# Four PSUM banks for the attention scores from step 10 of row 0 on, in a two-layer graph kernel

## The chip, the cores and the metric

One core of a Trainium2 chip runs the kernel. The metric is the device time of one execution in microseconds (us), the median of the runs shown. The engines have their usual names: TensorE (PE in the rows; PEld is its weight load), VectorE (DVE), ScalarE (ACT), GpSimd (POOL) and SyncE (SP), which issues the transfers.

## The reference

Input are x (8192 x 64), a 0/1 matrix adj (8192 x 8192, f32) and small weights. Two graph layers follow each other, each with a layer norm over the sum with its input:

```
h, q, k = lorentz_linear(x, W), lorentz_linear(h, Wq), lorentz_linear(h, Wk)
att     = adj * sigmoid((2 + 2 * qm @ k.T) / att_scale + att_bias)     # 8192 x 8192
support = att @ h ;  layer 0 = support / norm(support) ;  x1 = layernorm(x + layer 0)
h_neigh = (adj @ x1 + x1) / degree
layer 1 = relu([x1, h_neigh] @ W1 + b1), normalised ;  out = layernorm(x1 + layer 1)
```

`lorentz_linear` is a linear map whose row is rescaled: a sigmoid of column 0, a sum of squares of the rest, and a square root.

## The kernel before

adj is cut into 16 x 16 squares of 512 x 512. One *step* s works on one square: row s // 16, and a column that starts on the diagonal and wraps. A square has four *tiles* t of 128 neighbours each. For each tile of a step:

- *score* (`score`, L290 to L300): four f16 matmuls of 512 columns, two with `q1` (L295) and two with the swapped `q2` (L298), into one PSUM bank.
- *sigmoid* (`attention` on ScalarE, L538), in the same bank.
- *product* (`product` on VectorE, L644): the bank times the square of adj in the ring, into `prod[s % 2]` in SBUF; it counts up `prod_ready[t]`.

The *support* of a step (L349, eight matmuls of 512 columns) takes the four products into the bank `acc_sup`, summed over the sixteen steps of a row. TensorE does the support of step s - 1 during step s. The product of step s waits for the support of step s - 2, as the product buffer is double.

Steps 0 to 15 are row 0, and beside them h, q and k of all squares are made. `linear_h`, `turn_h` and `rows_h` make h, eight squares of 1024 rows, in banks 5 and 2 (one in bank 0); the last copy out of a bank (`rows_h(7)`) is made by ScalarE in step 8 and counts `h_rows_ready` up to 8. For q and k of square j the work goes round the engines: `linear_qk(j)` on TensorE (L328, banks 6 and 7), `square_qk` on ScalarE (L560, L561), `ratio_qk` on VectorE (seven small instructions, L699 to L705), the power `factor_qk` on GpSimd (L907), `scale_qk` on VectorE (L715, L716, L718), the high halves `high` on ScalarE (L568), the low halves `low` on GpSimd (L914), the turning `turn_qk` on TensorE (L339, eight transposes into bank 3), and the *stack* on ScalarE (L573, L574), from which scores read. Each engine has a written order, and runs it strictly. In step s of row 0 (until the last squares are through):

- TensorE: scores 0, 1; support s - 1; scores 2, 3; `turn_qk(s + 2)`; `linear_qk(s + 5)`; `turn_h` and `linear_h` in even steps.
- ScalarE: sigmoids 0, 1; `square_qk(s + 4)`; sigmoids 2, 3; stack s + 2; high halves s + 3; `rows_h`.
- VectorE: products 0, 1; `scale_qk(s + 3)`; products 2, 3; `ratio_qk(s + 4)`.
- GpSimd: low halves s + 2; power s + 4.

In row 0 the scores have only banks 0 and 1, for t even and odd. So scores 2 and 3 of a step wait for its own products 0 and 1, and the next step's scores 0 and 1 for products 2 and 3.

From step 16 on (`scores`, L280) each tile has a bank of its own (0 to 3), the support stands behind all four scores, and the matmuls of the second layer (L361 and L374) come in between. adj is read into a ring of ten squares of 1 MB; SP fills a slot again as soon as its square is used up. At the end come the last second-layer sums and the normalisations.

Of the kernel before, what the change touches and what calls it, by code (L numbers as in the profile page):

```python
# [16 lines left out]
NB = N // S  # L17
# [4 lines left out]
NCH = NT // CH  # L22
FULL = 32768.0
EPS = 1e-5
(ES, ESQ, ESK, ATT_BIAS, ATT_SCALE) = range(5)


FOLD_AT, SAVE_AT, RELEASE, TURN_AT, LIN_AT = 1, 2, 8, 9, 11

# [5 lines left out]
def row_of(s):  # L35
    return s // NB


def column_of(s):
    return (s // NB + s % NB) % NB  # L40
# [40 lines left out]
def two_layers(nc, adj_sq, x_nat, x_t, w_t, wqk_t, w1_rows, scalars, out):  # L81
    ctx = ExitStack()
    with ctx:
# [3 lines left out]
        def sem(name):  # L87
            return ctx.enter_context(nc.semaphore(name))

        def pb(name, shape, dt=F32):  # L90
            return ctx.enter_context(nc.psum_tensor(name, shape, dt))
# [20 lines left out]
        bank = [pb(f"bank{i}", [P, 512]) for i in range(8)]  # L112
        sc = bank[0:4]
# [11 lines left out]
        m = {n: sem(n) for n in names}  # L125
        scores_ready = [sem(f"scores_ready{t}") for t in range(T)]
        att_ready = [sem(f"att_ready{t}") for t in range(T)]
        prod_ready = [sem(f"prod_ready{t}") for t in range(T)]
# [52 lines left out]

        def score_bank(s, t):

            return sc[t % 2] if s < NB else sc[t]


        z_rows = h
# [91 lines left out]
        def _(pe):  # L279
            def scores(s):  # L280
                if s % NB == 0:
                    pe.wait_ge(m["q2_ready"], row_of(s) + 1)
                for t in range(T):
                    if s >= 1:
                        pe.wait_ge(prod_ready[t], s)
                    if s == NB and t < 2:
                        pe.wait_ge(prod_ready[t + 2], s)
                    score(s, t)

            def score(s, t):  # L290
                i, j = row_of(s), column_of(s)
                c = j * S + t * P
                to = score_bank(s, t)
                for o in (0, D):
                    pe.matmul(to[o:o + D, :], kst[:, c + o:c + o + D], q1[:, i * S:(i + 1) * S],  # L295
                              start=True, stop=False)
                for o in (0, D):
                    mm = pe.matmul(to[o:o + D, :], kst[:, c + o:c + o + D], q2[:, i % 2, :],  # L298
                                   start=False, stop=True)
                mm.then_inc(scores_ready[t], 1)  # L300

            def linear_h(n):
                if n == 1:
                    pe.wait_ge(m["x_next"], 16)
                if n == 2:
                    pe.wait_ge(m["x_loaded"], 16)
                if h_before[n] is not None:
                    pe.wait_ge(m["h_rows_ready"], h_before[n] + 1)
                for t in range(CH):
                    c = (n * CH + t) * P  # L310
                    mm = pe.matmul(h_bank[n][:, t * D:(t + 1) * D], xt[:, c:c + P], w_sb, start=True, stop=True)  # L311
                mm.then_inc(m["lin_h_ready"], 1)

            def turn_h(n):
                pe.wait_ge(m["h_ready"], n + 1)
                for i in range(CH // 2):
                    t = n * CH + 2 * i
                    mm = pe.transpose(h_bank[n][:, i * P:(i + 1) * P],
                                      h[:, t:t + 2, :].rearrange("p t d -> p (t d)"), ident[:, :])
                mm.then_inc(m["h_t_ready"], 1)  # L320

            def linear_qk(j):
                pe.wait_ge(m["h_rows_ready"], j // 2 + 1)
                if j >= 2:
                    pe.wait_ge(m["qk_ready"], j - 1)
                for t in range(T):
                    c = (j % 2 * T + t) * P
                    mm = pe.matmul(bank[6 + j % 2][:, t * P:(t + 1) * P], ht[:, c:c + P], wqk_sb,  # L328
                                   start=True, stop=True)
                mm.then_inc(m["lin_qk_ready"], 1)  # L330

            def turn_qk(j):
                pe.wait_ge(m["hi_ready"], j + 1)
                pe.wait_ge(m["lo_ready"], j + 1)
                if j >= 1:
                    pe.wait_ge(m["stacks_a"], j)
                for t in range(T):
                    for c, st in enumerate((st_q, st_k)):
                        mm = pe.transpose(st[:, t * P:(t + 1) * P], parts16[j % 2][:, t, c, :, :]  # L339
                                          .rearrange("p c d -> p (c d)"), ident16[:, :])  # L340
                mm.then_inc(m["stack_t_ready"], 1)

            def support(s):
                i, j, k = row_of(s), column_of(s), s % NB
                if k == 0 and i >= 1:
                    pe.wait_ge(m["sup_t_ready"], i)
                for t in range(T):
                    o = D * (t % 2)
                    mm = pe.matmul(acc_sup[o:o + D, :], h[:, j * T + t, :], prod[s % 2][:, t, :],  # L349
                                   start=k == 0 and t < 2, stop=k == NB - 1 and t >= 2)  # L350
                mm.then_inc(m["support_done"], 1)
# [78 lines left out]
            for s in range(NB):  # L430
                pe.wait_ge(m["stacks_a"], s + 1)
                if s == 0:
                    pe.wait_ge(m["q2_ready"], 1)
                for t in (0, 1):
                    if s >= 1:
                        pe.wait_ge(prod_ready[t + 2], s)
                    score(s, t)
                if s >= 1:
                    support(s - 1)
                for t in (2, 3):  # L440
                    pe.wait_ge(prod_ready[t - 2], s + 1)
                    score(s, t)
                if s + 2 < NB:
                    turn_qk(s + 2)
                if s + 5 < NB:
                    linear_qk(s + 5)
                if s % 2 == 0 and s // 2 + 3 < NCH:
                    turn_h(s // 2 + 3)
                if s % 2 == 0 and s // 2 + 4 < NCH:
                    linear_h(s // 2 + 4)  # L450
            for s in range(NB, STEPS):
                scores(s)
                support(s - 1)
                if is_lower(s - 1):
                    neighbours(s - 1)
                for n in range(AGAIN_BEFORE[s], AGAIN_BEFORE[s + 1]):
                    again(n)
                i, k = row_of(s) - 1, s % NB
                if i >= 0 and k == FOLD_AT:
                    fold_support(i)  # L460
                if i >= 0 and k == TURN_AT:
                    turn_x1(i)
                if i >= 0 and k == LIN_AT:
                    self_linear(i)
# [21 lines left out]
        def _(act):  # L486
# [47 lines left out]
            def attention(s, tiles=range(T)):  # L534
                for t in tiles:
                    act.wait_ge(scores_ready[t], s + 1)
                    of = score_bank(s, t)
                    act.activation(of[:, :], of[:, :], ACT.Sigmoid, bias=cst[:, 6:7],  # L538
                                   scale=cst[:, 5:6]).then_inc(att_ready[t], 1)
# [89 lines left out]
        def _(dve):  # L629
# [7 lines left out]
            def product(s, tiles=range(T)):  # L637
                n = PLACE["step", s]
                if s >= 2:
                    dve.wait_ge(m["support_done"], s - 1)  # L640
                dve.wait_ge(slot_landed[slot(n)], landed(n))
                for t in tiles:
                    dve.wait_ge(att_ready[t], s + 1)
                    dve.tensor_tensor(prod[s % 2][:, t, :], score_bank(s, t)[:, :], ring[:, slot(n), t, :], ALU.mult)\  # L644
                        .then_inc(prod_ready[t], 1)
# [362 lines left out]
```

## Time and profile before

| | us |
|---|---|
| median of 3 runs | 1508.72 (1507.1 to 1510.07) |
| the profiled execution, its own time | 1505.33 |
| its span | 1503.5 |
| mean granted clock of TensorE | 0.987 of 2.4 GHz |
| steps 0 to 15 (row 0) end, step 16 begins | 153.99 |
| busy over the span: TensorE, VectorE, ScalarE, GpSimd | 1452.8, 888.2, 844.9, 307.1 |

All times in the rows are counted from the start of the span. A busy TensorE isn't the same as a TensorE at its peak; matmuls overlap, so a duration is longer than the distance from one start to the next. How long a stretch takes is read from the starts.

### The profile page before, as it was taken

The numbers are of one execution on the slowest core, as the hardware profiler recorded it, in microseconds if no ns is written. First come the engines' busy times: TensorE is split into PE (matmuls) and PEld (weight loads), VectorE is DVE, ScalarE is ACT, GpSimd is POOL, SyncE is SP. The second block draws the span as 40 slices with busy tenths as digits, with TensorE's granted clock in tenths as the row PEclk, the third lists the DMA queues.
The fourth block names the chain that finished last, engine by engine and source line by source line (L and its number), as shares of the span: only waits on it lengthen the run. The fifth ranks groups of instructions, "written<-read, shape, count | busy, mean of one in ns | idle before, by whom it ended". The sixth has DMA issues, their size and how long they took to land.

```text
span 1503.5 us, 23859 instructions
## 1 busy us (share of the span) xinstructions
PE 1452.8 (97%) x9056; PEld 620.5 (41%) x9056; DVE 888.2 (59%) x1640; ACT 844.9 (56%) x1538; POOL 307.1 (20%) x680
## 2 busy tenths in 40 slices
PE   7897999999999999999999999999999999999994
PEld 6553444444444434344433434333333333333342
DVE  5777777666665656565564646445555454444377
ACT  3767777766665656565554545444444443444267
POOL 4433303213030303030110303003020030030357
PEclk9979999999999999999999999999999999999997
DMA  9434788779786968686876878677777777877881
GB/s 316 147 112 168 256 296 323 264 272 336 258 336 234 360 250 341 255 330 258 318 285 263 329 287 344 239 294 311 284 309 279 289 311 281 311 290 288 328 357 43
DMA packets 61848, 419.16 MB, mean 279 GB/s; under 512 B 7074, under 2 KB 11363, under 8 KB 11493
## 3 DMA queue, kind: packets, MB, share of 16 engines
q1 hardware_dynamic: 61734, 417.64, 73.1%
q8 instruction: 71, 1.16, 0.3%
q14 instruction: 43, 0.35, 0.1%
HBM read 415.52 MB, written 2.10 MB: 278 GB/s over the span
## 4 chain that ended last, share of the span: by engine, by line
PE 87%; issue 6%; DVE 4%; POOL 2%; ACT 1%; DMA 0%; POOLq 0%; SPq 0%; DVEq 0%; ACTq 0%
PE bank L349 28%; PE bank L295 14%; PE bank L374 14%; PE bank L298 14%; PE bank L361 14%; PE bank L383 1%; POOL one_and_x L914 1%; DVE h L755 1%; PE bank L397 1%; POOL degree L901 1%; DVE neighbour_t L727 0%; POOL relu_sums L907 0%; PE bank L391 0%; DVE q_row_swapped L764 0%; DVE x_of_row L765 0%
## 5 line engine op out<-in xcount | busy, mean ns | idle before, releaser
L538 ACT ACTIVATE bank<-bank,score_constants 128x512 f32<-128x512 f32 x1024 | 707.9, 749 | 564.3 <-PE bank L298 563.8
L644 DVE TENSOR_TENSOR product<-bank,adjacency_ring 128x512 f32<-128x512 f32 x1024 | 664.4, 689 | 292.4 <-ACT bank L538 291.6
L349 PE MATMUL bank<-product,h 128*64 128x512 f32 x2048 | 484.4, 594 | 0.0
L295 PE MATMUL bank<-q_stack,k_stack 128*64 128x512 f16 x2048 | 395.4, 382 | 8.0 <-DVE product L644 8.0
L298 PE MATMUL bank<-q_row_swapped,k_stack 128*64 128x512 f16 x2048 | 393.9, 381 | 0.0
L727 DVE TENSOR_TENSOR neighbour_t<-bank,neighbour_t 128x512 f32<-128x512 f32 x136 | 94.0, 691 | 283.5 <-PE bank L374 283.5
L374 PE MATMUL bank<-adjacency_ring,one_and_x 128*64 128x512 f32 x1088 | 255.1, 593 | 0.0
L361 PE MATMUL bank<-adjacency_ring,one_and_x 128*64 128x512 f32 x960 | 225.9, 592 | 0.0
L349 PEld LDWEIGHTS bank<-product,h 128*64 128x64 f32 x2048 | 144.6, 138 | 195.2 <-issue 150.3
L858 POOL TENSOR_TENSOR work_a<-support_nat 128x256 f32<-128x256 f32 x16 | 9.8, 614 | 1006.9 <-ACT support_nat L497 1006.9
L295 PEld LDWEIGHTS bank<-q_stack,k_stack 128*64 128x64 f16 x2048 | 116.5, 110 | 162.1 <-issue 65.1
L298 PEld LDWEIGHTS bank<-q_row_swapped,k_stack 128*64 128x64 f16 x2048 | 116.8, 110 | 139.2 <-issue 64.2
L374 PEld LDWEIGHTS bank<-adjacency_ring,one_and_x 128*64 128x64 f32 x1088 | 75.3, 137 | 148.7 <-issue 147.6
L361 PEld LDWEIGHTS bank<-adjacency_ring,one_and_x 128*64 128x64 f32 x960 | 67.4, 137 | 138.6 <-issue 138.6
L907 POOL TENSOR_TENSOR relu_sums<-relu_sums,plus_half 128x8 f32<-128x8 f32 x16 | 26.3, 1644 | 45.9 <-DVE relu_sums L705 45.9
L311 PE MATMUL bank<-w_folded,neighbour_t 65*128 65x64 f32 x128 | 24.9, 381 | 5.6 <-DMA w_folded<-wqk_t 5.6
L410 PE MATMUL bank<-w_folded,neighbour_t 128*128 128x65 f32 x128 | 19.4, 299 | 8.6 <-DVE neighbour_t L727 8.6
L311 PEld LDWEIGHTS bank<-w_folded,neighbour_t 65*128 65x128 f32 x128 | 24.8, 297 | 5.6 <-DMA w_folded<-wqk_t 5.6
L328 PE MATMUL bank<-w_folded,one_and_x 65*128 65x128 f32 x128 | 23.0, 338 | 3.0 <-DVE one_and_x L718 1.7
L845 POOL TENSOR_TENSOR work_a<-work_a 128x128 f32<-128x128 f32 (+4 forms) x80 | 23.4, 293 | 11.8 <-issue 0.6
L410 PEld LDWEIGHTS bank<-w_folded,neighbour_t 128*128 128x128 f32 x128 | 17.1, 208 | 20.9 <-DVE neighbour_t L727 18.4
L845 POOL TENSOR_TENSOR work_b<-work_b 128x128 f32<-128x128 f32 (+4 forms) x80 | 23.3, 291 | 11.4 <-issue 0.2
(115 smaller groups left out, 668.0 us busy)
## 6 DMA issues: line engine op xcount, KB each, us to landing
adjacency_ring<-adj_sq SPq DMA_DIRECT2D x392, 1024.0 KB, 6.9
x_of_row<-x_nat SPq DMA_DIRECT2D x16, 128.0 KB, 4.5
x<-product SPq DMA_DIRECT2D x16, 128.0 KB, 1.7
neighbour_t<-x_t SPq DMA_DIRECT2D x1, 1560.0 KB
neighbour_t<-x_t SPq DMA_DIRECT2D x2, 260.0 KB
w_rows_sb<-w_rows SPq DMA_DIRECT2D x1, 193.0 KB, 12.9
w_folded<-wqk_t SPq DMA_DIRECT2D x1, 32.5 KB
w_folded<-w_t SPq DMA_DIRECT2D x1, 16.2 KB
```

Of the source, the lines that this page charges most:

```text
L295: pe.matmul(to[o:o + D, :], kst[:, c + o:c + o + D], q1[:, i * S:(i + 1) * S], start=True, stop=False)
L298: mm = pe.matmul(to[o:o + D, :], kst[:, c + o:c + o + D], q2[:, i % 2, :], start=False, stop=True)
L311: mm = pe.matmul(h_bank[n][:, t * D:(t + 1) * D], xt[:, c:c + P], w_sb, start=True, stop=True)
L349: mm = pe.matmul(acc_sup[o:o + D, :], h[:, j * T + t, :], prod[s % 2][:, t, :], start=k == 0 and t < 2, stop=k == NB - 1 and t >= 2)
L361: mm = pe.matmul(acc_nb[o:o + D, :], with_one(j * T + t), ring[:, n, t, :], start=j == 0 and t < 2, stop=j == i - 1 and t >= 2)
L374: mm = pe.matmul(again_acc(n)[o:o + D, :], with_one(j * T + t), ring[:, slot(at), t, :], start=t < 2, stop=t >= 2)
L410: mm = pe.matmul(z_of(i)[:, t, :], nb_t[:, i, t * P:(t + 1) * P], w_lin[:, 2 * D:3 * D + 1], start=True, stop=True)
L538: act.activation(of[:, :], of[:, :], ACT.Sigmoid, bias=cst[:, 6:7], scale=cst[:, 5:6]).then_inc(att_ready[t], 1)
L644: dve.tensor_tensor(prod[s % 2][:, t, :], score_bank(s, t)[:, :], ring[:, slot(n), t, :], ALU.mult)\
L727: dve.tensor_tensor(nb_t[:, i, :], again_acc(n)[:, :], nb_t[:, i, :], ALU.add)\
L845: then(pool.tensor_tensor(dst, buf[:, :, 0:w], buf[:, :, w:2 * w], ALU.add))
L907: pool.tensor_tensor(fqk[j % 2], vqk[j % 2], phalf[:, 0:2 * T].rearrange("p (t c) -> p t c", c=2), ALU.pow)\
```

## The change

From step `FOUR` = 10 on, row 0's scores take the banks 0, 1, 2 and 5, one for each tile. The first use of banks 2 and 5 waits for the last of h's copies. A score then waits for the product of its own tile of the step before (in step 10 tiles 0 and 1 still wait for products 2 and 3 of step 9, which used their banks). The support of step s - 1 moves from between the pairs of scores to behind all four. At step 16 the extra wait of tiles 0 and 1 is dropped. ScalarE's and VectorE's order stays as it is; they take the bank from `score_bank`.

```
+FOUR = 10
...
-            return sc[t % 2] if s < NB else sc[t]
+            if s < FOUR:
+                return sc[t % 2]
+            return sc[t] if s >= NB else bank[(0, 1, 2, 5)[t]]
...
                 for t in range(T):
                     if s >= 1:
                         pe.wait_ge(prod_ready[t], s)
-                    if s == NB and t < 2:
-                        pe.wait_ge(prod_ready[t + 2], s)
                     score(s, t)
...
                 for t in (0, 1):
                     if s >= 1:
-                        pe.wait_ge(prod_ready[t + 2], s)
+                        pe.wait_ge(prod_ready[t + 2 if s <= FOUR else t], s)
                     score(s, t)
-                if s >= 1:
+                if s >= 1 and s < FOUR:
                     support(s - 1)
                 for t in (2, 3):
-                    pe.wait_ge(prod_ready[t - 2], s + 1)
+                    if s < FOUR:
+                        pe.wait_ge(prod_ready[t - 2], s + 1)
+                    elif s == FOUR:
+                        pe.wait_ge(m["h_rows_ready"], NCH)
+                    else:
+                        pe.wait_ge(prod_ready[t], s)
                     score(s, t)
+                if s >= FOUR:
+                    support(s - 1)
```

## Rows read from the trace of the kernel before

**Rows 1.** The page: busy times; the sigmoid's group (busy, mean ns).
```profile
PE 1452.8 (97%) x9056; PEld 620.5 (41%) x9056; DVE 888.2 (59%) x1640; ACT 844.9 (56%) x1538; POOL 307.1 (20%) x680
...
L538 ACT ACTIVATE bank<-bank,score_constants 128x512 f32<-128x512 f32 x1024 | 707.9, 749 | 564.3 <-PE bank L298 563.8
```
**Rows 2.** Windows of steps 10, 12, 13, 14, 16, under their heading.
```profile
core 0: us, PE busy (x) PEld busy (x) DVE busy (x) ACT busy (x) POOL busy (x), PEclk, DMA share, GB/s
119.79:126.31 6.52, 5.31 (x42) 2.80 (x42) 5.79 (x15) 5.03 (x10) 2.75 (x2) 1.00 0.42 161
...
132.36:138.87 6.51, 4.63 (x33) 1.62 (x33) 5.79 (x15) 4.34 (x8) 2.75 (x2) 1.00 0.45 161
138.87:143.91 5.04, 4.26 (x33) 1.77 (x33) 2.58 (x5) 3.82 (x7) 1.15 (x1) 1.00 0.55 211
143.91:148.95 5.04, 3.71 (x25) 1.32 (x26) 2.58 (x5) 3.50 (x6) 1.13 (x3) 1.00 0.57 208
...
153.99:157.59 3.60, 3.60 (x24) 1.68 (x26) 2.51 (x5) 2.76 (x4) 0.00 (x0) 1.00 0.59 184
```
**Rows 3.** TensorE's waits, 119.8 to 154, then to 1440: total, times, longest.
```profile
PE bank L295 <- DVE product L644: 5.1, 5, 1.3
...
PE bank L295 <- DVE product L644: 1.3, 1, 1.3
```
**Rows 4.** Timeline (start, duration) of VectorE, steps 12 and 13.
```profile
134.42 1.29 DVE L644 TENSOR_TENSOR product<-bank,adjacency_ring 128x512 f32<-128x512 f32 x2
136.22 1.10 DVE L715 TENSOR_TENSOR relu_sums<-relu_sums 128x8 f32<-128x8 f32 x1 [0.52 <-POOL relu_sums L907]
...
138.04 1.28 DVE L644 TENSOR_TENSOR product<-bank,adjacency_ring 128x512 f32<-128x512 f32 x2
140.43 1.29 DVE L644 TENSOR_TENSOR product<-bank,adjacency_ring 128x512 f32<-128x512 f32 x2 [1.11 <-ACT bank L538]
143.07 1.29 DVE L644 TENSOR_TENSOR product<-bank,adjacency_ring 128x512 f32<-128x512 f32 x2 [1.35 <-ACT bank L538]
```
**Rows 5.** Timeline of GpSimd: power 15, low halves 14 and 15.
```profile
134.56 1.64 POOL L907 TENSOR_TENSOR relu_sums<-relu_sums,plus_half 128x8 f32<-128x8 f32 x1 [3.75 <-DVE relu_sums L705]
136.16 1.15 POOL L914 TENSOR_TENSOR one_and_x<-one_and_x 128x512 f16<-128x512 f32 x1
139.73 1.15 POOL L914 TENSOR_TENSOR one_and_x<-one_and_x 128x512 f16<-128x512 f32 x1 [2.43 <-ACT one_and_x L568]
```
**Rows 6.** Timeline of ScalarE: stack 14, sigmoids 13; stack 15, sigmoids 14.
```profile
138.05 0.60 ACT L573 ACTIVATE k_stack<-bank 128x512 f16<-128x512 f16 x1 [0.80 <-PE bank L339]
...
139.54 1.42 ACT L538 ACTIVATE bank<-bank,score_constants 128x512 f32<-128x512 f32 x2
...
143.53 0.59 ACT L573 ACTIVATE k_stack<-bank 128x512 f16<-128x512 f16 x1
...
144.57 1.42 ACT L538 ACTIVATE bank<-bank,score_constants 128x512 f32<-128x512 f32 x2
```
**Rows 7.** Timeline of TensorE: turning 14, step 13; support 15, step 17.
```profile
137.41 0.61 PE L339 MATMUL bank<-ident,one_and_x 128*128 128x128 f16 x8 [1.02 <-issue]
138.87 0.41 PE L295 MATMUL bank<-q_stack,k_stack 128*64 128x512 f16 x2 [0.85 <-DVE product L644]
...
155.88 1.91 PE L349 MATMUL bank<-product,h 128*64 128x512 f32 x8
157.59 0.41 PE L295 MATMUL bank<-q_stack,k_stack 128*64 128x512 f16 x2
...
159.32 1.91 PE L349 MATMUL bank<-product,h 128*64 128x512 f32 x8
```
**Rows 8.** Windows of the clock's two falls; a support in the second.
```profile
75.90:82.70 6.80, 6.80 (x34) 5.12 (x33) 2.89 (x10) 3.04 (x6) 2.75 (x2) 0.51 0.41 154
...
92.90:103.20 10.30, 10.30 (x44) 6.70 (x44) 5.82 (x19) 4.71 (x10) 2.75 (x2) 0.51 0.29 103
...
99.64 3.62 PE L349 MATMUL bank<-product,h 128*64 128x512 f32 x8
```

## The prediction, made before the result was known

> **What bounds the kernel now.** I read the page's engine table first: TensorE is busy for 97% of the span, VectorE for 59%, ScalarE for 56% [rows 1]. Then the windows by step over the end of row 0 [rows 2]. A step of row 1 (the window from 153.99) takes 3.60 us and TensorE is busy in all of it. Steps 10 and 12 take 6.5 us each with VectorE busy for 5.79 of them (step 11 is alike), and steps 13, 14 and 15 take 5.04 us each with no engine full: 4.26 at most for TensorE, 2.58 for VectorE (step 15 repeats step 14's row). The table of waits says the same thing by cause: between 119.8 and 154 us TensorE waits 5.1 us for products, and from 154 to 1440 us only 1.3 us in all [rows 3]. So what is saved before step 16 starts (153.99) is passed on to the end whole, because from there TensorE has no slack to swallow it; and before that there are two different stretches, which the change must meet differently.
>
> **Steps 10 to 12: the bound is VectorE with GpSimd, and the change doesn't touch it.** The timeline of VectorE shows products, queries' scaling, products, ratios in one unbroken row [rows 4]: two products at 134.42 (1.29 us); a wait until GpSimd's power for square 15 is done; the scaling from 136.22 until 138.04; two products from 138.04 to 139.33. GpSimd's power runs 134.56 to 136.20 and its low halves for square 14 from 136.16 to 137.31 [rows 5]. None of those products waits for ScalarE. Four banks give VectorE its scores earlier, which it can't use. On TensorE, step 12 becomes:
> - step 12's scores on tiles 0 and 1 need only products 0 and 1 of step 11, so they start right behind square 13's turning, at about 131.4 instead of 132.36;
> - the support of step 11 then ends at about 135.15;
> - the turning of square 14 still stands in TensorE's order ahead of step 13's scores and waits for GpSimd's low halves (137.31): it stays at 137.41 [rows 7].
> So until 138.04 VectorE's and GpSimd's times are those of before. Gain of the change in steps 10 to 12: 0.
>
> **Offsets, all at 2.4 GHz.** Score's start to its sigmoid: 0.66 (143.91 in rows 2 to 144.57 in rows 6). Sigmoid's start to its product's: 0.89 (139.54 to 140.43, rows 6 and 4). Product's start to TensorE's next matmul: 0.84 (143.07 to 143.91, rows 4 and 2). Four scores: 1.73, so 0.43 each; a support: 1.71 (157.59 to 159.32, and 155.88 to 157.59, rows 7). ScalarE's step from tile to tile: 0.67 (two in 1.42, one alone 0.75, rows 6 and 1). A stack (two copies and the way to the next sigmoid): 1.04 (143.53 to 144.57, rows 6). A turning: about 0.5 to 0.6 (rows 7).
>
> **Step 13.** Before, its second pair of scores waited for products 0 and 1 of the same step, and products 2 and 3 came at 143.07, 2.64 us behind the first pair [rows 4]. After: scores 0 and 1 at 137.95, behind the turning; 2 and 3 when VectorE's products 2 and 3 of step 12 (138.04, 138.68) are done, 138.88 and 139.52. ScalarE is the last here: stack 14, from 138.05, and the high halves behind it keep it until 139.54 [rows 6], as before. Sigmoids 139.54, 140.21, 140.88, 141.55 (end 142.3); products 140.43, 141.10, 141.77, 142.44. Support of step 12: 139.95 to 141.67. The turning of square 15 (low halves ready 139.73 + 1.15 = 140.88, rows 5) 141.67 to 142.2, before at 142.51.
>
> **Step 14.** Scores 142.2 to 143.92 (product 3 of step 13 allows the last at 143.28). ScalarE: stack 15 from 142.3, sigmoids from 143.35 (1.22 us earlier than before's 144.57), products from 144.24. Support of step 13 to 145.64.
>
> **Step 15.** Scores from 145.64 instead of 148.95: gain 3.31. The last one waits for product 3 of step 14 (146.25 + 0.84 = 147.09) and costs 0.16. Support of step 14: 147.52 to 149.24.
>
> **Step 16** starts at 149.24 instead of 153.99: 4.75. Before, its scores also waited a little for step 15's last products (3.60 instead of 1.73 + 1.71 = 3.44, rows 2 and 7); all four products are done now (sigmoids 146.30 to 149.1, last product's release 150.03, needed at 150.53): 0.16. **Sum: 4.9 us.** As a check, what TensorE can't go below for steps 14 and 15 is 2 x 3.44 against 2 x 5.04, 3.2 us; the other 1.7 come from step 13.
>
> **What the change adds.** No matmul, no instruction on another engine. Waits: on TensorE's scores 2 and 3 one is exchanged for another, and step 16 loses two; I take them at 0 and bound them by +-0.1. The support comes behind four scores, so what waits for it is later: VectorE's product of step s + 1 needs the support of step s - 1. The closest case is step 16: support of step 14 done 149.24, product wanted 150.8, 1.5 us of cover. The wait on h's rows at step 10 is for a copy of step 8, long done. Loads: SP issues three squares 1 to 4.9 us earlier; they are for steps 23 to 25, and the windows show DMA at 0.42 to 0.59 of its engines in this stretch [rows 2]: 0.
>
> The sum is against the profiled execution's 1505.33 us (span 1503.5); the median of the three runs is 1508.72. I take 4.9 off the latter: **1503.8 us**. What can be told from no change is 0.2%, 3.0 us.
>
> **Rivals.**
> *The clock falls (gain mostly eaten).* In the changed order TensorE has nothing from 135.15 until 137.95 except eight transposes, 2.8 us, where before it had 1.02 + 0.61 + 0.85 = 2.48 [rows 7]. The granted clock has fallen twice in row 0, to 1.2 GHz, for 6.8 and 10.2 us [rows 8], each time after some scores, an idle stretch, eight transposes and narrow matmuls. In step 12 of before, with the gap of 2.48, it stayed at 2.4 GHz [rows 2]. At the lower level a support has 3.62 instead of 1.91 us [rows 8, 7], so every us there costs half a us once TensorE is the bound. With the shorter fall from about 138: 6.8 / 2 = 3.4, less about 0.2 that ScalarE hides; the gain is 1.7 and the time 1507.0. Against it: what follows is dense, wide matmuls, so the clock may come back sooner (a fall half as long, 3.4 us, would leave 4.9 - 1.7 = 3.2, 1505.5).
> The Trainium skill ("TensorE: Matmul & The Clock Gate", "A second HAM failure mode: psum-queue depth-cycling") says that cycling through PSUM banks with micro-idles between groups of matmuls makes the clock oscillate between its two levels; by that rule this rival's chance would grow, and the fall would be found in the gap named above. The same steps of the kernel before, with more and shorter idles, show 1.00 in every row of rows 2, against it.
> *Slower.* The clock falls in both idle stretches, that ahead of the turning of square 13 (129.75 to 131.4) and that ahead of square 14's, and stays down as long as both falls of before together, 17.1 us: 8.5 lost, 4.9 gained, +3.6: 1512.3. It decides from 9.8 us of the lower level on. Only the longer of the two falls exceeds that, and there narrow matmuls followed; here none do.
> *Little gain, the order doesn't pay.* If ScalarE, held by stacks, or a later turning made steps 13 and 14 wait as before, only step 15's and 16's own part would be left: 1.6 + 0.16 = 1.8, 1506.9. Against it: ScalarE is busy for 3.8 of 5.04 us in step 13 and 3.5 in step 14 [rows 2].
> *More.* VectorE's gap of 0.52 for GpSimd [rows 4], one in each of steps 10 to 12, goes: up to 1.6 more, 1502.2. Nothing in the change moves it.
>
> **Chances.** Forecast (gain 3.9 to 5.9) 0.58; one fall of the clock 0.19 (a third of it, the short fall, still above 3.0 us); little gain 0.10; more 0.05; slower 0.05; no change at all 0.03. Faster by over 0.2%: 0.58 + 0.05 + 0.07 = 0.70; within: 0.25; slower 0.05. Range 1502.0 to 1507.5: it holds forecast, more, and most of the two weak cases.
>
> **What would show it.** Right: steps 10 to 12 as long as before on VectorE, the turning of square 14 still 17.6 us behind step 10's first score; VectorE's four products of step 13 in one row, 0.67 apart; steps 14 and 15 about 3.4 us on TensorE without a wait for a product; step 16 starts 29.4 us behind step 10's start instead of 34.2. Wrong: steps from 16 on longer than before, or a granted clock under 1.00 after step 12; a time above 1505.8 with that clock at 1.00 would refute the sum itself.

## The result, and the profile after

The changed kernel is faster. Its seven executions have a median of 1499.58 us (1497.43 to 1502.36), seven of the kernel before, with the prediction's three among them, 1507.10 (1505.31 to 1510.07). The ratio is estimated at 0.9954 with a 95% interval of 0.9938 to 0.9970, that is 6.9 us less (4.5 to 9.3); the medians are 7.5 us apart. Forecast were 4.9 us less and a time of 1503.8, with a range from 1502.0 to 1507.5. The direction came as forecast and 4.9 lies in the interval of the saving, but the time lies below the range. The profiled execution took 1502.36 us with a span of 1500.6, only 2.9 us less than the span of before.

The windows by step of the changed kernel (start and end, length, then busy time and number of instructions of TensorE, its weight load, VectorE, ScalarE and GpSimd, the granted clock, the DMA share and GB/s), steps 10 to 17:

```profile
core 0: us, PE busy (x) PEld busy (x) DVE busy (x) ACT busy (x) POOL busy (x), PEclk, DMA share, GB/s
120.45:126.96 6.51, 5.31 (x42) 2.82 (x42) 5.78 (x15) 4.92 (x10) 2.75 (x2) 1.00 0.44 161
126.96:132.08 5.12, 4.17 (x33) 1.84 (x33) 4.39 (x11) 3.64 (x7) 2.75 (x2) 1.00 0.56 206
132.08:138.82 6.74, 4.53 (x35) 1.85 (x34) 6.01 (x17) 4.25 (x7) 2.75 (x2) 0.96 0.44 156
138.82:144.33 5.51, 5.51 (x33) 2.24 (x32) 3.72 (x6) 4.25 (x7) 1.16 (x1) 0.74 0.51 193
144.33:147.80 3.47, 3.47 (x27) 1.50 (x26) 1.45 (x3) 3.36 (x6) 1.13 (x3) 1.00 0.77 271
147.80:151.24 3.44, 3.44 (x26) 1.47 (x24) 2.99 (x5) 3.13 (x5) 0.00 (x0) 1.00 0.36 117
151.24:154.69 3.45, 3.45 (x27) 1.48 (x25) 2.63 (x6) 2.76 (x4) 0.00 (x0) 1.00 1.03 354
```

These answer to [rows 2]. Steps 10 to 12 together take 18.37 us against 19.08 before, but only because TensorE's step 13 starts earlier; what VectorE does in them has not moved (below). Steps 14 and 15 have gone from 5.04 to 3.47 and 3.44, step 16 from 3.60 to 3.45. From step 10's start to step 16's there are 30.79 us instead of 34.20. Step 13 is the odd one: 5.51 us, longer than before's 5.04, TensorE busy in all of it, and its clock at 0.74.

The timeline of TensorE in the changed kernel shows why (start, duration, the count of instructions merged, and in brackets the idle time before them):

```profile
133.96 1.88 PE L351 MATMUL bank<-product,h 128*64 128x512 f32 x8
138.05 0.84 PE L341 MATMUL bank<-ident,one_and_x 128*128 128x128 f16 x8 [2.21 <-issue]
138.82 0.64 PE L297 MATMUL bank<-q_stack,k_stack 128*64 128x512 f16 x2
...
141.97 1.88 PE L351 MATMUL bank<-product,h 128*64 128x512 f32 x8
143.78 0.62 PE L341 MATMUL bank<-ident,one_and_x 128*128 128x128 f16 x8
144.33 0.41 PE L297 MATMUL bank<-q_stack,k_stack 128*64 128x512 f16 x2
```

Behind the support at 133.96 there is nothing but the eight transposes until 138.82, and with them the clock falls: a pair of score matmuls has 0.64 us instead of 0.41. A window shows the level:

```profile
138.30:141.70 3.40, 3.40 (x21) 1.56 (x20) 2.06 (x5) 2.78 (x5) 1.10 (x1) 0.50 0.13 19
```

So the profiled execution met the first rival, at the place named for it, though for 3.4 us and not for 6.8. On VectorE, where [rows 4] showed two pairs of products in step 13 and two waits, there is now one block, with one wait each in steps 13, 14 and 15:

```profile
135.06 1.29 DVE L653 TENSOR_TENSOR product<-bank,adjacency_ring 128x512 f32<-128x512 f32 x2
136.87 1.10 DVE L724 TENSOR_TENSOR relu_sums<-relu_sums 128x8 f32<-128x8 f32 x1 [0.52 <-POOL relu_sums L916]
...
138.68 1.28 DVE L653 TENSOR_TENSOR product<-bank,adjacency_ring 128x512 f32<-128x512 f32 x2
141.30 2.63 DVE L653 TENSOR_TENSOR product<-bank,adjacency_ring 128x512 f32<-128x512 f32 x4 [1.34 <-ACT bank L547]
146.30 2.63 DVE L653 TENSOR_TENSOR product<-bank,adjacency_ring 128x512 f32<-128x512 f32 x4 [2.37 <-ACT bank L547]
149.32 2.63 DVE L653 TENSOR_TENSOR product<-bank,adjacency_ring 128x512 f32<-128x512 f32 x4 [0.40 <-ACT bank L547]
```

Counted from step 10's start, step 12's products stand at 14.61 (135.06 - 120.45), before at 14.63 (134.42 - 119.79), and the turning of square 14 at 17.60, before at 17.62: steps 10 to 12 gave VectorE nothing. In the table of waits (total, times, longest) from 120 to 1440 us no wait of TensorE for a product is left ([rows 3] had 5.1 us; the 1.3 us of its second window is the last of those five waits over again, the one that ends at 153.99, and from 155 us on the view names none); the 4.1 us under "issue" are the turnings waiting for the low halves.

```profile
PE bank L341 <- issue: 4.1, 3, 2.2
PE bank L330 <- DVE one_and_x L727: 0.3, 1, 0.3
```

Against the span, 3.41 us saved up to step 16 and 0.15 in it make 3.56; step 10 started 0.66 us later than in the profile of before (120.45 against 119.79); 2.9 are left, which is the difference of the spans. That 0.66 has nothing to do with the change, which begins behind it, and it was the first hint that the two executions compared are not alike in their clock.

### The profile page after: what moved, and what is told of

Its sections match the earlier page's. It is cut to its first block, busy times and chain, and to the rows that moved or that the text cites. A ratio compares the mean times of both kernels' runs of the same rounds, so it can differ in the third digit from the quotient of the medians.

```text
span 1500.6 us, 23858 instructions
## 1 busy us (share of the span) xinstructions
PE 1453.6 (97%) x9056; PEld 621.3 (41%) x9056; DVE 888.0 (59%) x1640; ACT 844.5 (56%) x1538; POOL 307.1 (20%) x680
## 4 chain that ended last, share of the span: by engine, by line
PE 88%; issue 5%; DVE 3%; POOL 2%; ACT 1%; DMA 0%; POOLq 0%; SPq 0%; DVEq 0%; ACTq 0%
PE bank L351 28%; PE bank L297 14%; PE bank L376 14%; PE bank L300 14%; PE bank L363 14%; PE bank L385 1%; POOL one_and_x L923 1%; DVE h L764 1%; PE bank L399 1%; POOL degree L910 1%; DVE neighbour_t L736 0%; POOL relu_sums L916 0%; PE bank L393 0%; DVE q_row_swapped L773 0%; DVE x_of_row L774 0%
## 6 DMA issues: line engine op xcount, KB each, us to landing
w_folded<-wqk_t SPq DMA_DIRECT2D x1, 32.5 KB
```

## Experiments

All differences of medians are to the kernel before in the same series on the same chip; intervals are 95%. The ratio is an estimate of its own and can differ from the quotient of the medians by up to 0.001. "Warm" is a kernel whose idle is filled with redundant matmuls. The kernel before ran 35, 23 and 27 times in three series (medians 1505.2, 1505.1 and 1505.5), and 12 times more as a run of its own.

| kernel | runs | median (range), us | ratio to before | mean clock |
|---|---|---|---|---|
| before, all series pooled | 97 | 1505.2 (1501.0 to 1511.0) | | 0.985 to 0.992 |
| change, again | 12 | 1499.8 (1497.4 to 1506.9) | 0.9974 [0.9960, 0.9988] | 0.985 to 0.993 |
| four from 13 | 12 | 1500.8 (1497.2 to 1505.8) | 0.9972 [0.9956, 0.9989] | 0.986 to 0.993 |
| four from 14 | 10 | 1503.1 (1499.6 to 1507.8) | 0.9983 [0.9967, 1.0000] | 0.985 to 0.990 |
| banks alone | 12 | 1503.5 (1499.4 to 1509.4) | 0.9989 [0.9971, 1.0008] | 0.986 to 0.991 |
| support alone | 10 | 1507.7 (1503.3 to 1512.2) | 1.0018 [1.0002, 1.0033] | 0.986 to 0.991 |
| change, step 12 filled | 12 | 1501.1 (1496.3 to 1503.9) | 0.9972 [0.9956, 0.9988] | 0.986 to 0.993 |
| before, warm (two series) | 6, 12 | 1498.9, 1501.8 | 0.9964, 0.9976 | 0.993 to 0.994 |
| change, warm (two series) | 6, 6 | 1497.0, 1495.5 | 0.9946, 0.9942 | 0.992 to 0.994 |
| change, warm and early | 10 | 1498.9 (1495.8 to 1500.7) | 0.9959 [0.9944, 0.9974] | 0.992 to 0.994 |

**The kernel before, again.**

> The kernel before, unchanged, to read the granted clock of its runs. Schedule theory (the change is worth 4.9 us less what a fall of the clock costs, and the 6.9 us measured hold some 2 us that come from the clock): the runs of the kernel before spend longer at 1.2 GHz in row 0 than those of the changed kernel. The changed kernel's seven runs have mean clocks 0.988 to 0.993, median 0.990; I expect a median of 0.987 here, and the run with the highest clock near 1503. Rival (the steps 10 to 16 themselves gained more than 4.9 in the unprofiled runs): the clocks of both kernels are alike, median 0.990, and the time at a like clock differs by 6.9.

Measured: 1505.38 (1501.41 to 1509.02), clocks 0.986 to 0.992, mean 0.9887. The clock of the kernel before came as expected, but not the difference between the kernels: over all executions the mean clock is 0.9888 for the kernel before (97) and 0.9891 for the changed one (19), 0.0003 apart (-0.0007 to 0.0014, by resampling). A fall of 3.4 us takes 0.001 off the mean, so no difference of the size of one fall in every execution is seen; a smaller one isn't excluded. What shows is how wide one and the same kernel spreads, in groups: five executions at 1501.2 to 1501.8 with a clock of 0.991, four at 1502.7 to 1503.4 with 0.992 and four at 1502.9 to 1503.1 with 0.988, up to 1508.8 to 1510.0 with 0.986 (35 executions of one series). The mean clock alone doesn't set the time. And this profile of the kernel before holds the fall that I had taken for a risk of the change. Windows of this second profile of the kernel before: steps 10 to 12, 13, 14 and 15:

```profile
119.46:138.53 19.07, 14.18 (x105) 6.26 (x105) 16.90 (x42) 13.91 (x25) 8.25 (x6) 1.00 0.46 166
138.53:145.18 6.65, 5.88 (x32) 2.71 (x33) 2.67 (x5) 4.00 (x7) 1.15 (x1) 0.74 0.49 160
145.18:155.26 10.08, 7.42 (x48) 2.64 (x49) 5.16 (x9) 6.34 (x10) 1.12 (x3) 1.00 0.59 208
```

Step 13 takes 6.65 instead of 5.04, so the fall costs 1.6 us here; in the changed kernel it costs 30.79 - 29.31 = 1.5 (29.31 is the same stretch without a fall, below).

**The change once more.**

> The changed kernel once more, with more executions. In the runs so far the times of one kernel fall into groups, each with its own mean clock: the kernel before has a group at 1501.2 to 1501.8 (clock 0.991), one at 1502.7 to 1503.4 (0.992), and others up to 1511.0. Clock theory (which group an execution falls into is set by how the clock's falls in row 0 lie, and the change is worth 4.9 in each group): the lowest group is at 1496.3 to 1496.8 and the second at 1497.5 to 1498.5, and the ratio of the medians lies at 0.9967 +- 0.0015, so that the 0.9954 of the first comparison was partly the luck of which groups its seven executions fell into. Rival (the change itself is worth 6.9): lowest group at 1494.3, ratio 0.9954.

Measured: 0.9974, inside what was expected, and the rival's 0.9954 is just outside its interval. The lowest group is at 1497.4 to 1497.8 (five of all 19, with clocks of 0.988 and 0.993), the next at 1499.0 to 1499.9 (seven). The lowest is 1 us above what I expected, and only 3.7 below the lowest of the kernel before in this series (1501.04): in the changed kernel no execution of 19 came under 1497.4, while with step 12 filled one came to 1496.3, 4.9 below the lowest of the kernel before in that series (1501.22). Its profile has the schedule with the clock at 1.00, steps 10 to 15:

```profile
119.25:125.98 6.73, 5.30 (x41) 2.81 (x41) 6.00 (x16) 5.46 (x11) 2.75 (x2) 1.00 0.47 158
125.98:131.10 5.12, 4.17 (x33) 1.84 (x33) 4.40 (x11) 3.63 (x7) 2.75 (x2) 1.00 0.59 206
131.10:137.61 6.51, 4.30 (x34) 1.71 (x32) 5.79 (x15) 4.25 (x7) 2.75 (x2) 1.00 0.44 161
137.61:141.86 4.25, 4.25 (x34) 1.69 (x32) 3.09 (x7) 4.14 (x7) 1.16 (x1) 1.00 0.37 127
141.86:145.33 3.47, 3.47 (x26) 1.49 (x26) 2.31 (x5) 3.47 (x7) 1.13 (x3) 1.00 0.77 276
145.33:148.78 3.45, 3.45 (x28) 1.47 (x25) 3.00 (x5) 3.13 (x5) 0.00 (x0) 1.00 0.77 273
```

The clock was at 1.00 in step 12 too, with the same idle of 2.21 us ahead of the turning: of the two profiles of the changed kernel one has the fall there and one has not. The 6.73 of step 10 holds 0.2 us left over from a fall that ends in step 9 (VectorE's products of step 12 stand 14.83 us behind step 10's start instead of 14.61). Start to start 29.53 us, 29.31 without the left-over, forecast 29.45; saved up to step 16 are 34.20 - 29.53 = 4.67, or 4.9 without it, and 0.15 in step 16.

**Parts of the range of steps.** `FOUR = 13` and `FOUR = 14` instead of 10, nothing else.

> The change from step 13 on alone (steps 10 to 12 as before, two banks and the support between the pairs). Schedule theory (steps 10 to 12 are bound by VectorE with GpSimd, the gain is made in steps 13 to 16): the gain stays within 0.5 us of the whole change's in the profile; from step 10's start to step 16's 29.5 to 30 us with the clock at 1.00 (step 13's first scores can only start when products 2 and 3 of step 12 are done, 1.0 us later than in the change, but ScalarE is the last there, at the same time as before), against 34.2 before. Rival (four banks gain in every step): six steps' gain becomes three's, 2.5 us instead of 4.9, start to start about 31.7. On the clock: the idle stretch ahead of step 13 is split by scores as before, so fewer falls at that place than in the changed kernel.

> The change from step 14 on alone. Schedule theory: step 13 keeps its 5.04 us, steps 14 and 15 go at TensorE's pace of about 3.45; from step 10's start to step 16's 31.0 us at a full clock, against 34.20 before and 29.5 with the change, so that 3.2 us of the gain are steps 14 and 15 and 1.5 to 1.7 are step 13. Rival (step 13's gain is only had because four banks work already in steps 10 to 12, or steps 14 and 15 keep waiting for stack 15): 30 or 32.5 us.

Windows of four from 13, steps 12 and 13, and of four from 14, steps 13 to 15:

```profile
134.19:140.70 6.51, 4.63 (x32) 1.62 (x33) 5.78 (x15) 4.33 (x8) 2.75 (x2) 1.00 0.44 161
140.70:144.89 4.19, 4.19 (x32) 1.75 (x32) 3.03 (x5) 3.44 (x6) 1.16 (x1) 1.00 0.65 221
```

```profile
140.82:145.86 5.04, 4.26 (x33) 1.77 (x34) 2.58 (x5) 3.82 (x7) 1.16 (x1) 1.00 0.62 211
145.86:149.40 3.54, 3.54 (x25) 1.40 (x26) 2.40 (x5) 3.41 (x6) 1.12 (x3) 1.00 0.55 183
149.40:152.84 3.44, 3.44 (x26) 1.47 (x24) 2.49 (x5) 2.76 (x4) 0.00 (x0) 1.00 0.80 248
```

Step 10 to step 16, start to start, is 30.17 us (121.63 to 151.80) for four from 13 and 31.09 (121.75 to 152.84) for four from 14; the second is as expected (31.0), the first is missed by a little (29.5 to 30, within 0.5 us of the whole change; it is 0.9 above 29.31), and the rivals (31.7; 30 or 32.5) fall. So of the 4.9 us up to step 16, 3.1 are steps 14 and 15, 0.9 come with step 13, and the last 0.9 are that step 13's first scores need not wait for VectorE's last products of step 12: I had thought that ScalarE, held by stack 14, hid all of that, but with the scores at 140.70 TensorE is behind by the time of step 14, which starts 23.26 us behind step 10's start (144.89 - 121.63) and in the whole change 22.40 (144.20 - 121.80, with step 12 filled, below). Steps 10 and 11 give nothing.

**The two halves of the change alone.** Banks alone keeps the support between the pairs:

```
-                if s >= 1 and s < FOUR:
+                if s > FOUR:
+                    for t in (2, 3):
+                        pe.wait_ge(prod_ready[t], s)
+                if s >= 1:
                     support(s - 1)
                 for t in (2, 3):
...
```

> Four banks from step 10, but the support stays between the two pairs of scores, and so waits for products 2 and 3 of the step before in front of scores 2 and 3. Schedule theory: the loop product 3, support 1.71, scores, sigmoids, product is 4.77 us a step, and I get 1.6 us of gain by the start of step 17 (about 0.3 in each of steps 13 to 15 and the rest in step 16, whose last score waits). Rival (more banks alone bring the gain, the place of the support is nothing): 4.5 to 4.9 us.

TensorE's waits in front of supports from step 10 to 16 (2.4 us in all, four times), and the support of step 14 in its timeline:

```profile
PE bank L351 <- DVE product L652: 2.4, 4, 1.1
```

```profile
153.45 1.94 PE L351 MATMUL bank<-product,h 128*64 128x512 f32 x8 [1.06 <-DVE product L652]
```

From step 10's start (124.33) to step 17's (160.26, the last support at 158.54 and its 1.72) there are 35.93 us against 37.80: a gain of 1.9 (expected 1.6; by the medians 1.8, which its interval can't tell from nothing). The support waits for product 3 and holds up scores that have free banks.

Support alone keeps two banks and puts the support behind all four scores.

> The other half of the change alone: two banks as before, but from step 10 on the support stands behind all four scores. Schedule theory: scores of the next step still wait for products 2 and 3 of this one, a loop of 2 x 2.4 us plus what the pairs cost, 4.8 to 5.0 us a step against 5.04; gain 0 to 0.5 us in all, the steps 13 to 16 start at the same time as before within 0.5. Rival (the place of the support is the larger part): with the banks alone worth about 1.8 by the medians, this one would be worth about 3.

It is slower: median +2.6 us. That was missed, and a trace tells why. From step 10's start to step 16's its profile has 38.17 us (119.23 to 157.40) against 34.20, with one fall of the clock at about 136 in it. Its waits from step 10 to 16, and in step 14 the turning of square 15, ScalarE's stack, the sigmoids and the second pair of scores:

```profile
PE bank L295 <- DVE product L646: 9.8, 6, 2.2
```

```profile
146.32 0.62 PE L339 MATMUL bank<-ident,one_and_x 128*128 128x128 f16 x8
146.88 0.41 PE L295 MATMUL bank<-q_stack,k_stack 128*64 128x512 f16 x2
...
146.98 0.60 ACT L575 ACTIVATE k_stack<-bank 128x512 f16<-128x512 f16 x1 [1.44 <-PE bank L339]
...
147.95 1.42 ACT L540 ACTIVATE bank<-bank,score_constants 128x512 f32<-128x512 f32 x2
...
149.58 0.41 PE L295 MATMUL bank<-q_stack,k_stack 128*64 128x512 f16 x2 [1.66 <-DVE product L646]
```

The support no longer covers the way round of the first pair, so TensorE waits 1.66 us in front of the second; and the turning, which before stood right behind the scores, now stands behind a support of 1.7 us, so ScalarE gets its stack later and the sigmoids later still. I had counted the loop of scores and products and left out the turning that moves with the support. By the medians the halves by themselves save 1.8 us and cost 2.6, and the whole change saved 5.3 in the second half's series: the gain isn't the sum of the halves.

**Filling step 12.** Nine pairs of 512-column matmuls into bank 6 ahead of the turning of square 14:

```
+                if s == 12:
+                    fill(acc_again, 9)
```

> The change, and in step 12 nine pairs of matmuls of 512 columns into a bank that nobody reads, ahead of the turning of square 14, so that TensorE's idle stretch there (2.21 us by the changed kernel's profile) is filled with 1.94 us of work. Schedule theory with the clock: no fall at that place; step 10's start to step 16's is 29.45 us in the profile instead of 30.79, and the median is 0.5 to 1.5 us below the change's. Rival (the fall costs nothing that counts, or the filling delays the turning): same as the change or slower by up to 1 us.

In its profile the fill takes 2.11 us and leaves 0.26 of idle, the clock is at 1.00 and steps 10 to 16 take 29.31 us (121.80 to 151.11), 1.48 less than with the fall. The median is not lower than the change's (1501.1 against 1499.6 and 1499.8), only the lowest execution is (1496.3 against 1497.4). So the 1.5 us are the price of the fall in the schedule; the median doesn't show them. That the fill prevents the fall isn't shown by this profile either, as the second profile of the unfilled change had no fall there. The falls earlier in row 0 (two in this profile, of 6.8 us each) are still there, and move the time by more.

**Keeping the clock up.** In steps 2, 4, 6 and 8 four pairs of matmuls into the bank h has just left, beside step 12's fill; and the same for the kernel before, with four pairs in steps 10, 11, 12, 14 and 15:

```
+                if s in (2, 4, 6, 8):
+                    pe.wait_ge(m["h_rows_ready"], s // 2 + 3)
+                    fill(h_bank[s // 2 + 2], 4)
```

> The change, with four pairs of idle 512-column matmuls (0.86 us) ahead of the turning in steps 2, 4, 6 and 8 into the bank that h has just left, and nine pairs in step 12; they lie in TensorE's idle of about 1.0 us there (2.2 in step 12). Clock theory: the falls of the clock in row 0, which stand behind these stretches in all profiles so far, go or become rare; the mean clock is 0.992 to 0.993 in nearly all executions, the median 1496.5 to 1498.5 and the spread under 4 us instead of 5 to 9. Rival (falls don't matter much, as VectorE bounds row 0): the median stays at that of the change within 1 us.

> The kernel before with the same four pairs in steps 2, 4, 6 and 8, and four pairs into an unused bank in steps 10, 11, 12, 14 and 15. Clock theory: median 1501 to 1503 instead of about 1505, spread under 4 us, and the difference to the change with its clock kept up is 4.9 +- 0.7 us, the schedule's price with the clock taken out. Rival (the change is worth 6.9 by itself, or half of its gain is fewer falls): a difference of 6.5 or more, or of 3 or less.

> The kernel before with filled idle once more. Its first six executions were all at 1498.8 to 1499.0 and its clock rose at 45 us; those of the changed kernel with filling had two at 1494.0 to 1494.3 and four at 1497.0 to 1497.9, and the profiled one of these four had its clock rise at 53 us. Theory (with the falls gone there are two groups for each kernel, by when the clock first rises, and the change is worth 4.9 in each): here a second group appears at 1501.9 to 1502.8 beside 1498.9. Rival (the kernel before is only 2 us slower when its clock is kept up, and half of the change's gain was fewer falls): all executions at 1498.8 to 1499.0 again, while the changed kernel keeps its two groups.

> The changed kernel with filled idle once more, beside the kernel before with filled idle on the same chip. Theory: two groups, 1494.0 to 1494.3 and 1497.0 to 1497.9; lowest against lowest 4.9 us below the kernel before with filling. Rival: the difference of the lowest is under 3.

Both kernels get faster, by idle work alone: the one before from 1505.1 to 1498.9 and from 1505.5 to 1501.8, the changed one to 1497.0 and 1495.5. In the first series the changed kernel came as expected and the kernel before faster than expected. That series gave a difference of 1.9 and spoke for the rival (3 or less), the second one of 6.3. The second showed the missing group, and the two together have two groups for each kernel:

| | lower group | upper group | mean |
|---|---|---|---|
| before, warm (18) | 1498.7 to 1499.5 (11) | 1501.8 to 1503.4 (7) | 1500.3 |
| change, warm (12) | 1493.4 to 1494.4 (5) | 1496.7 to 1497.9 (7) | 1495.9 |

Lowest against lowest 5.3, lowest of the upper groups (1501.8 and 1496.7) 5.1, means 4.5 (3.3 to 5.6, by resampling the executions). The groups go with the clock's first rise: it is at 45 to 46 us in three profiles, all of lower groups (both of the kernel before, spans 1497.0 and 1497.3, and one of the changed kernel, span 1492.2), and at 53 us in one, of the changed kernel's upper group (span 1495.3). The upper group of the kernel before was not profiled. Windows of an early and of the late one, from 40 us to step 10 and from there to step 16; first the kernel before, then the changed one:

```profile
40.00:113.31 73.31, 66.43 (x507) 37.56 (x503) 61.06 (x170) 58.07 (x108) 33.87 (x24) 1.00 0.38 136
113.31:147.52 34.21, 30.17 (x226) 12.94 (x226) 24.66 (x54) 24.06 (x40) 10.55 (x10) 1.00 0.53 185
```

```profile
40.00:116.68 76.68, 70.43 (x507) 40.61 (x503) 61.16 (x170) 58.07 (x108) 33.85 (x24) 1.00 0.36 132
116.68:145.99 29.31, 26.88 (x203) 12.03 (x204) 24.38 (x53) 23.53 (x40) 10.54 (x10) 1.00 0.54 189
```

The second row of each is steps 10 to 15: 34.21 against 29.31, 4.90 us with the clock at full speed in both. The first row shows the price of the late rise, as all work up to step 10 is the same in both kernels: step 10 starts at 113.31 us with the early rise and at 116.68 with the late one. The changed kernel's profile with the early rise starts it at 113.49 and has 29.41 us from there to step 16:

```profile
113.49:142.90 29.41, 28.20 (x205) 12.76 (x205) 24.58 (x53) 23.53 (x40) 10.53 (x10) 0.94 0.56 188
```

Set against the kernel before, these two profiles with an early rise account for the spans: 34.21 - 29.41 = 4.80 up to step 16, 0.15 in it, less the 0.18 of the later start, are 4.8 us, and the spans are 1497.0 and 1492.2. The 0.94 in this row is a fall of 3.4 us in step 11. It costs 0.1 us (29.41 against 29.31), where the one in step 13 cost 1.5: step 11 waits for VectorE and GpSimd, while step 13 takes 4.25 us with TensorE busy in all of it. (The clock column shows 1.00 before the first rise too; there it is read from the matmuls, 0.64 us instead of 0.41.)

**Raising it earlier.** Four pairs of f32 matmuls in three idle stretches before step 0.

> The changed kernel with the filling, and three more idle stretches filled before step 0: one pair of f32 matmuls of 512 columns ahead of the first turning of h, one behind it, two ahead of the turning of square 1 (TensorE sits idle there for 1.5, 1.3 and 2.1 us). Theory: the clock rises before 45 us in every execution, and only the lower group stays or one still lower: median 1492 to 1494.5. Rival (the clock's first rise doesn't follow from these stretches, or the filling delays the chain of the first squares): median 1496 to 1499.

Missed, and in the rival's range: median 1498.9, and the first rise not before 45 us but at 56 in the profile. The fills don't fit into the idle stretches at the lower clock (two pairs take 3.68 us where TensorE was idle for 2.13); step 0's first scores moved from 39.09 to 41.19 us. Whether longer matmuls there can raise the clock at all stays open.

## Why the prediction was right and wrong

1. *Steps 10 to 12 give nothing; the turning of square 14 stays.* Right for VectorE and for the turning, 17.60 us behind step 10's start (forecast 17.6). Four from 13 keeps all but 0.9 us of the gain, and those are not won in steps 10 to 12 but by what they leave for step 13.
2. *Steps 13 to 16.* Right in mechanism and size: 29.31 us at full clock for a forecast of 29.45. Steps 14 and 15 gave 3.1 (3.2), step 13 with its earlier start 1.8 (1.7), step 16 0.15 (0.16). Step 14 starts 22.40 us behind step 10's start, forecast 142.2 - 119.79 = 22.41. Only my expectation for four from 13 let ScalarE hide a late start of step 13's scores, and half of the 1.8 hangs on that start. The four products of step 13 stand in one block of 2.63 us.
3. *Downstream nothing swallows it.* Right: with the 0.66 us of the late start, span and steps agree, and so they do in the two profiles of the filled kernels with an early rise (4.8 and 4.8 us). The 1.3 us of waits that [rows 3] seemed to show behind step 16's start belong ahead of it; no wait for a product is left there.
4. *The clock.* A rival in place of a term. The fall is where it was named, but the price was mis-sized: I took the shorter fall that [rows 8] showed, 6.8 us, for 3.2 us of cost; it lasted 3.4 us and cost 1.5, near the 1.7 that the prediction named for a fall half as long. Nor is it shown to be a cost of the change: the kernel before has the same fall in its second profile, for 1.6, and each kernel has it in one of two profiles. By the Trainium skill's rule ("TensorE: Matmul & The Clock Gate", "A second HAM failure mode: psum-queue depth-cycling"), that a kernel which cycles through PSUM banks with micro-idles between groups of matmuls has its clock oscillate between the two levels, this rival's chance was to grow. The clock does swing between its two levels in row 0 of all unfilled profiles here. Whether four banks differ from two in this isn't shown: steps 0 to 9 have two banks in both kernels, and the mean clocks (0.9888 over 97 executions, 0.9891 over 19) can't tell a fall in some of the executions, nor when the clock first rises, as that column shows 1.00 ahead of it.
5. *The step that failed: the level.* I took 4.9 us off 1508.72, the median of three executions. Over 97 executions the kernel before has a median of 1505.2 and goes from 1501.0 to 1511.0; 1508.72 lies in its upper quarter, and the profiled execution's 1505.33 was at hand as a second opinion and was put aside. 4.9 off 1505.2 is 1500.3, and the 19 executions of the changed kernel have a median of 1499.8. So 3.5 of the 4.2 us by which the time lies under the forecast are the level, and the other 0.7 are within the scatter of seven executions. The range had a term for each cost in the schedule and none for where the three executions stand in the kernel's own spread. That the three came out so high was bad luck; that the forecast had no term for it was the mistake.
6. *The size of the first comparison.* 6.9 us by the ratio is more than the schedule gives, though 4.9 is inside its interval (4.5 to 9.3). The second comparison has 3.9 by the ratio (0.9974) and 5.3 by the medians, all 97 and 19 executions together a difference of means of 4.9 (3.7 to 6.1, resampled). The 19 hold the first comparison's seven; with its seven of the kernel before put in as well (104) it is 5.1. Taken together they agree with the 5.0 us that the schedule shows (4.9 up to step 16 and 0.15 in it); the surplus of the first is explained as which executions it happened to hold, and the groups make that plausible. It isn't shown execution by execution, as only profiled ones have the clock's course.

## What to carry to other kernels

When a step's loop goes round three engines, count what every engine has in it before giving it more banks: here four banks were worth 1.55 us a step where only the way round was the bound, and nothing where VectorE and GpSimd were. Banks and order are one change: the banks alone gave about 1.8 us, the new order alone cost 2.6, both together gave 4.9. And where the clock's falls put a kernel's executions into groups 2 to 10 us apart, a few executions say little on a change of 5 us: take the level from many executions, and compare the same stretch of the schedule at the same clock, which gave 4.8 to 4.9 here each time. Lowest against lowest is coarser: it gave 3.7 for the unfilled kernels and 5.3 for the filled ones. And look whether idle matmuls in the stretches ahead of the falls are worth as much as the change, as here (6.2 and 3.7 us by the medians of two series on the kernel before, and it then goes on to 1495.5 with the change).

## What the runs showed of the hardware

The same program takes from 1501.2 to 1511.0 us on one chip (35 executions), and the profiles differ by when TensorE's clock first rises (at 45 us in one profile of the kernel before and at 53 in the other; the late rise has step 10 start 3.1 to 3.4 us later in the filled kernels) and in which of the poorly filled stretches of row 0 it falls (for 3.4, 6.8 or 10.2 us). Redundant matmuls of 0.86 us in four idle stretches of 1.0 us left no fall before step 10 in any of the five profiles of such kernels; the nine others have two or three falls before step 16. In one of the five, the fastest profiled execution of all with a span of 1492.2, the clock still fell once for 3.4 us in step 11, whose idle wasn't filled, for 0.1 us of time. What a fall costs is set by what the step waits for: 0.1 us there, 1.5 and 1.6 in step 13.
